# Two mixture-of-experts layers: token rows gathered from inverted slot tables, and the shared expert's tiles handled by ScalarE and GpSimd

**Trace summary.** One profiled execution on the slowest core, in us unless ns is written; L12 is line 12 of the kernel. 1 busy time (PEld: TensorE's weight loads), 2 busy tenths in 40 slices (PEclk: granted clock), 3 DMA queues, 4 the chain that ended last, 5 costly groups with the idle time before them and its releaser, 6 DMA issues.

```text
span 390.5 us, 6270 instructions
## 1 busy us (share of the span) xinstructions
PE 286.9 (73%) x1509; PEld 202.5 (52%) x1510; DVE 208.9 (53%) x577; ACT 132.9 (34%) x379; POOL 123.8 (32%) x172
## 2 busy tenths in 40 slices
PE   0002678898999999995585899977679199999800
PEld 0001545676777777773473577755345165666400
DVE  2799858432333433433599967766654034444414
ACT  1534766011222122211175667745602022223100
POOL 7063410672032223233503224000057303343333
PEclk9999999899999999998579999999989679999965
DMA  6999980223137775201600000000013212323155
GB/s 238 343 339 432 392 238 2 79 98 96 29 107 228 228 245 166 69 29 55 215 0 0 3 2 1 0 2 2 1 54 109 95 41 69 88 88 94 41 170 183
DMA packets 22199, 45.57 MB, mean 117 GB/s; under 512 B 3424, under 2 KB 15456, under 8 KB 21408
## 3 DMA queue, kind: packets, MB, share of 16 engines
q1 hardware_dynamic: 17840, 36.07, 28.1%
q0 software_dynamic: 3360, 9.21, 6.6%
q10 hardware_dynamic: 976, 0.02, 0.1%
HBM read 28.69 MB, written 16.60 MB: 116 GB/s over the span
## 4 chain that ended last, share of the span: by engine, by line
PE 40%; DVE 18%; issue 14%; POOL 12%; DMA 8%; ACT 4%; ACTq 1%; POOLq 0%; SPq 0%; DVEq 0%
PE bank L784 15%; PE bank L803 8%; POOL xg L402 7%; PE bank L891 4%; POOL yd L415 3%; DMA wr<-in_wr 3%; PE bank L905 2%; PE bank L811 2%; PE bank L793 2%; DVE x L1316 2%; DVE negmax L1339 2%; PE bank L919 2%; DMA tmp<-yd 2%; PE bank L753 1%; DMA tmp<-xg 1%
## 5 line engine op out<-in xcount | busy, mean ns | idle before, releaser
L784 PE MATMUL bank<-W,tmp 128*128 (+2 forms) x328 | 115.9, 491 | 1.2 <-DVE tmp L1251 1.2
L1259 DVE COPY tmp<-bank 128x384 f32<-128x384 f32 (+1 forms) x54 | 26.6, 493 | 100.7 <-PE bank L793 100.7
L784 PEld LDWEIGHTS bank<-W,tmp 128*128 128x128 f32 x328 | 60.6, 195 | 31.2 <-issue 13.6
L803 PE MATMUL bank<-W,tmp 128*128 (+1 forms) x272 | 69.9, 390 | 0.2 <-DVE tmp L1259 0.2
L415 POOL DMA_INDIRECT yd<-tmp,idx x38 | 36.6, 963 | 102.8 <-DVE tmp L1277 63.7
L803 PEld LDWEIGHTS bank<-W,tmp 128*128 128x128 f32 x272 | 48.8, 196 | 5.3 <-issue 0.6
L402 POOL DMA_INDIRECT xg<-rows,slot x32 | 31.0, 968 | 48.9 <-DVE slot L1232 39.7
L595 ACT ACTIVATE tmp<-bank 128x341 f32<-128x341 f32 (+1 forms) x36 | 15.6, 433 | 80.8 <-PE bank L784 80.8
L643 ACT ACTIVATE tmp<-bank,negmax 128x256 f32<-128x256 f32 x64 | 29.8, 472 | 18.8 <-DVE negmax L1339 18.6
L891 PE MATMUL bank<-ctx_n,W 128*128 (+1 forms) x128 | 35.1, 405 | 1.5 <-ACT W L674 1.4
L585 ACT ACTIVATE tmp<-bank 128x256 f32<-128x256 f32 x38 | 14.6, 384 | 50.4 <-PE bank L811 50.4
(11 more groups left out here) (153 smaller groups left out, 369.3 us busy)
## 6 DMA issues: line engine op xcount, KB each, us to landing
W<-in_w SPq DMA_DIRECT2D x4, 2132.0 KB, 22.7
W<-in_w SPq DMA_DIRECT2D x9, 704.0 KB, 4.4
xg<-W SPq DMA_DIRECT2D x2, 3096.0 KB, 27.9
tmp<-xg SPq DMA_DIRECT2D x38, 129.0 KB, 2.1
tmp<-yd SPq DMA_DIRECT2D x16, 256.0 KB, 4.7
W<-in_w SPq DMA_DIRECT2D x1, 1066.0 KB, 10.5
ctx_t<-in_ctx_t SPq DMA_DIRECT2D x2, 512.0 KB, 5.9
x<-in_x SPq DMA_DIRECT2D x2, 512.0 KB, 8.1
```

Source lines behind the costliest of these rows:

```text
L784: last = mm(ps[bank][:, 0:n], xTt[T.par][:, k, :], l.w[:, bass.ds(w + (k * l.per_kb + at), n)], start=(k == 0), stop=(k == KB - 1))
L803: last = mm(bank, hT[T.par][:, c, :], l.w[:, bass.ds(w + (l.down + c * D), D)], start=(c == 0), stop=(c == C - 1))
L1259: v.tensor_copy(hT[T.par][:, 0:l.chunks, :].rearrange("p c t -> p (c t)"), ps[5][:, 0:l.chunks * P]).then_inc(l.hT_ready, 1)
```

**Timings so far.**

- median of 3 runs: 392.36 us (391.69 to 393.56)
- span of the profiled execution: 390.5 us
- TensorE (PE) busy: 286.9 us, 73%
- VectorE (DVE) busy: 208.9 us, 53%
- ScalarE (ACT) busy: 132.9 us, 34%
- GpSimd (POOL) busy: 123.8 us, 32%
- chain that ended last: PE 40%, DVE 18%, issue 14%, POOL 12%, DMA 8%, ACT 4%
- DMA: 45.57 MB, HBM written 16.60 MB

**Task.**

```python
# layer 0 (hidden width 341); gates are the two largest probabilities, normed
shared = silu(x @ sw1.T) * (x @ sw3.T) @ sw2.T
top_p, top_i = top_k(softmax(x @ wr.T), 2)
h = silu(einsum('bsd,ehd->bseh', x, ew1)) * einsum('bsd,ehd->bseh', x, ew3)
return shared + einsum('bsed,bse->bsd', einsum('bseh,edh->bsed', h, ew2), gates)

# layer 1 (hidden width 224); the gate scales the expert's input row
order = argsort(flat_sel, stable=True)
token_idx = order // TOPK
routed_in = xf[token_idx] * top_scores_sorted[:, None]
h = silu(ragged_dot(routed_in, w1, counts)) * ragged_dot(routed_in, w3, counts)
routed_out = ragged_dot(h, w2, counts)
out = silu(xf @ sw1) * (xf @ sw3) @ sw2
out = out.at[token_idx].add(routed_out)
```

**Patch.**

- VectorE no longer writes a slot per pair. It writes one-hot tables, of each pair's tile and of its place in the tile, and TensorE multiplies them (16 bf16 matmuls) to the inverse: for each slot the pair number and, in three bf16 parts, the gate.
- The normed rows go to HBM in order (two plain stores), with no fill and no scatter. GpSimd gathers each routed tile from there with one indirect DMA, up to 6 tiles ahead, the first ones among the shared tiles.
- For shared tiles, ScalarE applies silu and also copies the second half of `up`, the transposed `h` and the result out of PSUM; GpSimd multiplies to `h` and adds the result to x. VectorE touches no shared tile.
- Shared tiles read `xT` directly; the copy into a tile buffer is gone there.
- The order of work is unrolled in place of the loops; weights of both layers are loaded at once, and `ctx_n` after layer 0's.

```diff
+        xn = rows[0][:, :].rearrange("p (i c) -> p i c", c=D)
+        xg = [rows[1][:, i * D:(i + 1) * D] for i in range(AHEAD)]
...
+        where = quant[:, 0:TOPK * NT * P].rearrange("p (m c) -> p m c", c=P)
+        what = quant[:, TOPK * NT * P:TOPK * NT * (P + PARTS * ROUTED)].rearrange("p (m c) -> p m c", c=PARTS * ROUTED)
...
-        xgd = [nc.dram_tensor(f"xg{n}", [SLOTS, ROW], F32, kind="Internal").ap() for n in range(2)]
+        xnd = [nc.dram_tensor(f"xn{n}", [B * S, D], F32, kind="Internal").ap() for n in range(2)]
...
+        def routed_pairs(eng, l, t, step, finish):
+
+            for n in range(t, 2 * FEWEST):
+                step(n)
+            last = last_of(eng, l)
+            for q in range(FEWEST, MOST + 1):
+                if q < MOST:
+                    with eng.If(last > q):
+                        step(2 * q)
+                        step(2 * q + 1)
+                with eng.If(last == q):
+                    finish(2 * q)
+
...
             sp.dma_start(W0[:, E * H0:(E + 1) * H0], w_dram[0][:, E]).then_inc(l0.shared_in, 16)
-            sp.wait_ge(fill_built, 1)
-            slots0 = l0.xg.rearrange("(j p) c -> p j c", p=P)
-            sp.dma_start(slots0, fill).then_inc(l0.filled, 16)
-            sp.dma_start(ctx_n[:, :, :, :], A["ctx_n"]).then_inc(ctx_n_in, 16)
             for e0 in range(0, E, 2):
                 sp.dma_start(W0[:, e0 * H0:(e0 + 2) * H0].rearrange("p (e n) -> p e n", e=2),
                              w_dram[0][:, e0:e0 + 2]).then_inc(l0.routed_in, 16)
-
-            slots1 = l1.xg.rearrange("(j p) c -> p j c", p=P)
-            sp.dma_start(slots1, fill).then_inc(l1.filled, 16)
-
-            def load_slots(l, T, first):
-
-                if not first:
-                    sp.wait_ge(l.transposed, T.t - NT - 1)
-                    sp.wait_ge(l.meta_ready, T.t - NT - 1)
-                sp.dma_start(xg[T.par], l.xg.rearrange("(j p) c -> j p c", p=P)[bass.ds(T.t - NT, 1)]
-                             .rearrange("j p c -> (j p) c")).then_inc(l.xg_loaded[T.par], 16)
-
...
+            def store_rows(l):
+
+                for half in range(2):
+                    pool.wait_ge(l.normed, (half + 1) * NT // 2)
+                    n = half * NT // 2
+                    g.dma_start(l.rows.rearrange("(i p) d -> p i d", p=P)[:, n:n + NT // 2], xn[:, n:n + NT // 2, :]
+                                ).then_inc(l.rows_stored, 16)
+
+            def split_gates(l):
+
+                def part(n):
+                    return gate3[:, :, n:n + 1].rearrange("p m c -> p (m c)")
+
+                pool.wait_ge(l.gates_ready, 1)
+                steps.do(g.tensor_copy(part(0), gate[:, :]))
+                steps.do(g.tensor_tensor(gate_left[:, :], gate[:, :], part(0), ALU.subtract))
+                steps.do(g.tensor_copy(part(1), gate_left[:, :]))
+                steps.do(g.tensor_tensor(part(2), gate_left[:, :], part(1), ALU.subtract))
+
+            def spread_gates(l):
+
+                pool.wait_ge(l.tile_onehot, 1)
+                g.tensor_tensor(what[:, :, 2 * ROUTED:5 * ROUTED].rearrange("p m (c a) -> p m c a", c=3),
+                                in_tile.unsqueeze(2).to_broadcast([P, TOPK * NT, 3, ROUTED]),
+                                gate3[:, :, :].unsqueeze(3).to_broadcast([P, TOPK * NT, 3, ROUTED]), ALU.mult
+                                ).then_inc(l.gate_parts, 1)
+
+            def gather(l, t):
+
+                j = t - NT
+                if j >= AHEAD:
+                    pool.wait_ge(l.transposed, j - AHEAD + 1)
+                g.indirect_dma_start(out=xg[j % AHEAD], out_offset=None, in_=l.rows,
+                                     in_offset=bass.IndirectOffsetOnAxis(ap=comes_from[:, j:j + 1], axis=0)
+                                     ).then_inc(l.gathered[j % AHEAD], 16)
+
+            def scatter_back(l, t):
+
+                j = t - NT
+                pool.wait_ge(l.y_by_dve, j + 1)
+                g.indirect_dma_start(out=l.yd, out_offset=bass.IndirectOffsetOnAxis(ap=goes_to[:, j:j + 1], axis=0),
+                                     in_=yrow[t % 2], in_offset=None).then_inc(l.scattered[t % 2], 16)
+
+            def hidden(l, t):
+
+                pool.wait_ge(l.up_read, 2 * t + 2)
+                at_least(pool, l.hT_psum, t - 1)
+                g.tensor_tensor(hbuf[t % 2][:, 0:l.hidden], sU[t % 2][:, 0:l.hidden], sV[t % 2][:, 0:l.hidden], ALU.mult
+                                ).then_inc(l.h_by_pool, 1)
+
+            def add_shared(l, t):
+
+                pool.wait_ge(l.y_by_act, t + 1)
+                g.tensor_tensor(x[:, t, :], x[:, t, :], ys[t % 2], ALU.add).then_inc(l.shared_added, 1)
+
+            def shared(l):
+
+                store_rows(l)
+                for n in range(2):
+                    steps.mark(g.memset(hbuf[n][:, l.hidden:l.chunks * P], 0.0))
+                steps.settle()
+                for t in range(NT):
+                    hidden(l, t)
+                    if t == l.gates_at:
+                        split_gates(l)
+                    if t == l.parts_at:
+                        spread_gates(l)
+                    if t == l.gather_at:
+                        pool.wait_ge(l.slots_ready, 1)
+                        pool.wait_ge(l.rows_stored, 32)
+                    if t >= l.gather_at:
+                        gather(l, NT + t - l.gather_at)
+                    if t >= 1:
+                        add_shared(l, t - 1)
 
...
-                for t in range(NT, NT + 3):
-                    keep_meta(l, Tile(0, t))
+                for t in range(2 * NT - l.gather_at, NT + AHEAD):
+                    gather(l, t)
+                add_shared(l, NT - 1)
                 for t in range(NT, TILES):
-                    if t + 3 < TILES:
-                        with where_rows(t + 3):
-                            keep_meta(l, Tile(0, t + 3))
+                    if t + AHEAD < TILES:
+                        with where_rows(t + AHEAD):
+                            gather(l, t + AHEAD)
                     with where_rows(t):
-                        scatter_back(l, Tile(0, t))
+                        scatter_back(l, t)
 
...
+                def copy_v(t):
+                    at = 2 * (t % 2)
+                    vv = ps[at][:, l.hidden:2 * l.hidden] if 2 * l.hidden <= 512 else ps[at + 1][:, 0:l.hidden]
+                    s.activation(sV[t % 2][:, 0:l.hidden], vv, ACT.Copy).then_inc(l.up_read, 1)
+
+                def drain_h(t):
+                    act.wait_ge(l.hT_psum, t + 1)
+                    at_least(act, l.y_psum, t - 1)
+                    s.activation(hT[t % 2][:, 0:l.chunks, :].rearrange("p c t -> p (c t)"), ps[5][:, 0:l.chunks * P],
+                                 ACT.Copy).then_inc(l.hT_by_act, 1)
+
+                def drain_y(t):
+                    act.wait_ge(l.y_psum, t + 1)
+                    at_least(act, l.shared_added, t - 1)
+                    s.activation(ys[t % 2], y_bank(t), ACT.Copy, scale=l.tg).then_inc(l.y_by_act, 1)
 
...
+                silu(0)
+                copy_v(0)
+                silu(1)
+                copy_v(1)
+                for t in range(NT - 2):
+                    drain_h(t)
+                    silu(t + 2)
+                    copy_v(t + 2)
+                    drain_y(t)
+                drain_h(NT - 2)
+                fill_routed(NT)
+                fill_routed(NT + 1)
+                drain_h(NT - 1)
+                drain_y(NT - 2)
+
+                def step(t):
+                    silu(t)
+                    fill_routed(t + 2)
+                    if t == NT:
+                        drain_y(NT - 1)
+
+                def finish(t):
+                    silu(t)
+                    silu(t + 1)
+
+                act.wait_ge(l.slots_ready, 1)
+                routed_pairs(act, l, NT, step, finish)
 
...
+                def invert():
+
+                    pe.wait_ge(l.id_parts, 1)
+                    pe.wait_ge(l.gate_parts, 1)
+                    for m in range(TOPK * NT):
+                        if m % NT == 0:
+                            pe.wait_ge(l.place_onehot, m // NT + 1)
+                        last = mm(ps[6][:, 3 * P:3 * P + PARTS * ROUTED], where[:, m, :], what[:, m, :],
+                                  start=(m == 0), stop=(m == TOPK * NT - 1))
+                    last.then_inc(l.slot_psum, 1)
+
+                def step(t):
+
+                    if t + 1 == NT:
+                        pe.wait_ge(l.routed_in, 16 * (E // 2))
+                        pe.wait_ge(l.slots_ready, 1)
+                        transpose_x(NT)
+                    before_t, after_t = weights(t - 1), weights(t + 1)
+                    if t + 2 > NT:
+                        transpose_x(t + 2)
+                    up(t + 1, after_t)
+                    if t == l.rank_at:
+                        rank_pairs()
+                    if t == l.invert_at:
+                        invert()
+                    transpose_h(t)
```

(225 more changed lines are left out.)

296 lines of the change are left out of this document (115 added, 181 removed).

**Estimate beforehand.** TensorE was taken to set the pace of both MoE layers, its waits and low-clock stretches being what can be won. 6 + 17 - 3 - 4 = 16 us faster gave 376 us, range 368 to 386.

**Outcome.** The kernel now needs 1.7% more time.

The changed kernel takes 399.21 us (398.99 to 400.55, 4 runs) against 392.93 us for the kernel before (391.69 to 393.56, 4 runs): 1.7% slower, ratio 1.0167 with a 95% interval of 1.0139 to 1.0194. The forecast was 376 us.

The account below looks back on a forecast made before the run.

Parts of the forecast that it names:

- removing the fill: Ahead of the expert layers: removing the fill and the copies of rows lies off the path, so no gain counted.
- a gain of 4.5 us: Layer 0: 2.9 us of wait plus 3 us for slowed matmuls and handoff, less about 1.5 us for new matmuls.
- the 2.9 us wait: Layer 0, first shared tile: TensorE waits 2.9 us for `h` behind VectorE's routing; with `h` on GpSimd it goes.
- The slowed matmuls after the wait: Layer 0: slowed matmuls after the wait for `h`, with the handoff to routed tiles, worth another 3 us.
- a gain of 11.5 us: Layer 1: 17 us won from waits and slow stretches, less about 1.5 for new matmuls and 4 for GpSimd.
- the 8.1 us until dispatched rows had landed: Layer 1, before the routed tiles: TensorE's 8.1 us wait for dispatched rows to land and be loaded, counted as won.
- the slow matmuls after that pause: Layer 1: four matmuls at 3.19 us against 1.67; slow stretches behind both waits counted as about 5 us won.
- GpSimd's share: Layer 1, shared tiles: GpSimd needs 2.6 us per tile, spreading the gates 2 to 3 us; 4 us taken as lost.
- The routed steps: Both layers, on TensorE: unchanged; gather and scatter take 2.5 us of GpSimd, under layer 1's 2.8 us step.
- the routed stage of layer 1 did not fall behind: Opposite case: this stage falls behind 1 us in 18 tiles, part of ending at about 414 us; chance of slower 0.05.

**Why the prediction was wrong.**

**The main cause was not in the sum.** The prediction counted only the two expert layers; removing the fill, it said, lies off the path. That step failed: it put the start at nothing and did not look at what the new order of loads does to the first 24 us. The change issues layer 0's routed weights, four loads of 2,132 KB, at 3.5 us in place of 16.6. The second of two router weight loads, 8 KB issued at 3 us, then lands at 23.7 us in place of 14.3, and ScalarE's first operations, which the layer norm of the first block needs, wait for it. With these four loads moved early in the kernel before, and nothing else, it took 402.3 us against 392.9. With SyncE made to wait for the small loads in the changed kernel, and nothing else, it took 389.9 us against 399.2. So the early loads cost 9.3 us, and without them the change is 0.8% faster. The view that pointed to it was at hand: in the kernel before, the chain of waits begins with 11.3 us of `DMA wr<-in_wr`, the longest single piece before the matmuls, and the diff takes away what stood ahead of the four large loads in SyncE's queue, the wait for the fill, the fill and `ctx_n`. The late load holds layer 1's router weights, and `tanh` reads only the gates; ScalarE waits for all five small loads at once. A wait for the gates alone was not tried.

Between forecast and outcome lie 23 us: 16 that were to be won and, between the two profiled executions, 7 that were lost. The start is the largest term, 9.3; layer 0 makes 6.3, layer 1 3.4, and the ends of the layers 4.1.

The Trainium skill, in DMA: Bandwidth & Descriptors, section "Queues, rings and completion order", states that each DMA engine takes turns between queues by packets, and that a semaphore's increment lands only after every earlier write of that engine, whatever its queue. The traces fit both, with 8 KB landing 20.7 us after issue beside the early large loads and 11.3 in the kernel before; which of the two makes the delay no run here shows.

**Layer 0: a gain of 4.5 us was forecast, 1.8 us were lost, 2.3 in its shared tiles less 0.5 in the routed ones.** The step was: `h` by GpSimd, so the 2.9 us wait behind VectorE's routing goes. The engine of the wait changed, and the wait stayed, at 2.13 us: GpSimd's order puts the splitting of the gates, which waits for the same routing work on VectorE, ahead of the second tile's product. A wait in an in-order queue holds back all that stands behind it, as it did on VectorE. The slowed matmuls after the wait, which the prediction took as won, stayed too: `down` 2.77 us and `up` 2.73 where the steady state has 1.46 and 2.46.

**Layer 1: a gain of 11.5 us was forecast, 8.1 us came.** One part of the mechanism was right: the 8.1 us until dispatched rows had landed went, and so did the slow matmuls after that pause; shared and routed tiles together take 87.5 us in place of 95.6. GpSimd's share was mis-sized. The prediction took 4 us for what GpSimd's longer queue costs; one wait alone, behind the spread of the gates, was 4.59 us, and the slow matmuls after it come on top (`up` 3.19 us against 1.67). Its sum used a duration of GpSimd taken away from VectorE's one-hot tables, 0.70 us for 256 numbers; beside them an addition of that size took 1.70.

With splitting and spreading on VectorE as well as the small loads first, the kernel took 381.4 us: 8.5 us less than with the small loads first alone. Of the 7.9 us between the two profiled executions 3.5 are in layer 0's shared tiles, 3.1 in layer 1's, the rest spread. So keeping this work on GpSimd cost 8.5 us, through its queue and through the two engines slowing each other, which are not told apart. With both of these put right, the kernel is 11.5 us faster than the kernel before; 16 were forecast.

**The routed steps** were expected to stay as they are, and in layer 0 they did (86.2 and 85.6 us): a gather and a scatter per tile fit beside TensorE's step, and the routed stage of layer 1 did not fall behind. Of the 5.3 us won there, 2.7 are in the first three steps, where the slow start is gone, and 1.4 in the step before the last `up`, where TensorE had waited 1.21 us for VectorE.

**The ends of the layers** were not in the sum either: 1.9 us from layer 0's last `down` to layer 1 and 2.2 us in the tail. In both, the last tile's drain waits for an earlier scatter. In the tail, before and then after:

```profile
371.90 0.15 DVE L1272 CAST idx<-meta 128x1 int32 x1 [1.43 <-DMA yd<-tmp,idx]
```

```profile
378.52 0.42 DVE L1344 TENSOR_SCALAR tmp<-bank 128x256 f32<-128x256 f32 x1 [3.50 <-DMA yd<-tmp,goes_to]
```

That scatter, issued at 373.95 us, landed 4.5 us later, where most land in 2.4, and the DMA view shows a packet of instructions (queue q8) in between, at about 375.5 us; in the kernel before there is none in the tail. The unrolled code has 18 such packets in place of 10. In both kernels together 10 of 76 scatters took 3.0 us or more, nine after and one before, and each of them had such a packet while it was under way; of the other 66 four had. With the small loads first, and with the gates on VectorE as well, late scatters came at both ends again, at 3.6 to 4.5 us. That the packets delay the scatters is read from the traces and was not tried.

The parts together: +9.3 (start) + 2.3 - 0.5 (layer 0) + 1.9 - 2.7 - 5.3 (layer 1) + 2.2 = +7.2 us, by rounding 0.1 more than lies between the two spans, 390.5 and 397.6.

**What to carry to other kernels.**

When a change moves or removes a wait ahead of large loads, look at which small loads are in flight then and who waits for them; here one load of 8 KB decided over 9 us. When work is moved off a busy engine, follow the wait into the new engine's queue, and let nothing that itself waits stand ahead of what the bounding engine needs. Size an operation by a row measured while the neighbour engine is as busy as it will be.

**What the runs showed of the hardware.**

GpSimd's and VectorE's operations take longer side by side, and not only large ones. Timeline of the kernel after, from layer 0 and from layer 1:

```profile
71.26 0.90 POOL L434 TENSOR_TENSOR tmp<-tmp 128x341 f32<-128x341 f32 x1 [5.38 <-ACT tmp L629]
71.44 0.80 DVE L1013 TENSOR_TENSOR R<-R,rs 128x64 f32<-128x64 f32 x1
...
297.49 0.70 POOL L434 TENSOR_TENSOR tmp<-tmp 128x224 f32<-128x224 f32 x1
297.61 0.62 DVE L1278 TENSOR_SCALAR rank<-rank 128x16 int32<-128x16 int32 x1
```

The VectorE operation of 64 numbers, 0.23 us a little earlier, ends 0.08 us after GpSimd's. The addition of 256 numbers on GpSimd took 0.72 us alone and 1.70 us beside the tables, its product of 224 numbers 0.66 and 1.37. The Trainium skill, in GPSIMD Engine Reference, section "Specifications", states that GpSimd shares its SBUF (on-chip memory) interfaces with VectorE, with contention for VectorE's instructions that have two SBUF inputs or run in a 2-port performance mode. The row of 64 numbers agrees, both its operands being in SBUF. The row of 16 numbers has one tensor operand and took 0.62 us, against 0.16 for the same line in layer 0; in which mode it ran no row shows. That an operation on one engine makes the other's longer is read from such rows side by side; no run changed it alone.

After the longest pause of layer 1 in either kernel TensorE's matmuls ran slow: four `up` matmuls took 3.19 us after a wait of 8.1 us in the kernel before and again 3.19 us after one of 4.6 us in the kernel after, against 1.67 us in the steady state. The granted clock was 0.50 in both slow stretches, the lower of the two levels (1.2 and 2.4 GHz), and 1.00 in the steady state. Such a wait on the path costs more than its own length, here 1.5 us more in these four matmuls alone. The waits of 1.39 and 1.40 us in the same stage were followed by `up` at 1.67 us.
